# Linear attention on one core: the decay exponent completed by TensorE in PSUM instead of by VectorE in SBUF

### What does this kernel compute?

```python
def step(carry, inp):
    S, z = carry
    q_t, k_t, v_t, beta_t, mix_t, g_t = inp
    beta_eff = jnp.minimum(jax.nn.sigmoid(beta_t) * r, 0.9999)
    outer = jnp.einsum('bhd,bhe->bhde', k_t, v_t).astype(jnp.float32)[:, :, None]
    S = S * beta_eff[..., None, None] + g_t[:, :, None, None, None] * outer
    z = z * beta_eff[..., None] + g_t[:, :, None, None] * k_t[:, :, None, :]
    num = jnp.einsum('bhd,bhjde->bhje', q_t, S)
    denom = jnp.einsum('bhd,bhjd->bhj', q_t, z) + EPS
    w = jax.nn.softmax(mix_t, axis=-1)[..., None]
    y_t = jnp.sum(num / denom[..., None] * w, axis=2)
    return ((S, z), y_t)
```

### What does the change do?

TensorE adds -c_s and the mask in PSUM: `crowsn` holds the negated rows, a product of it with a 0/1 matrix `selr` opens the 512 columns of the bank, the four selector products add c_t, and a product of the identity with the bf16 mask `cmaskb` closes them. ScalarE reads the bank and takes the exponential straight from it. VectorE's four operations a step and their tile are gone, and with them the semaphore `e_used`. ScalarE makes one more copy a pass, and two more constants are loaded. The mask is now added, where a minimum was taken before.

```diff
+        selr, cmaskb = s.sb("dn_selr", [48, 4, 4 * P], BF16), s.sb("dn_cmaskb", [P, 4 * P], BF16)
+        crowsn = s.sb("dn_crowsn", [48, NB * P], BF16)
...
-                    sp.wait_ge(loaded, 16 * 7)
+                    sp.wait_ge(loaded, 16 * 9)
...
                             if n >= 2:
                                 pe.wait_ge(m_done, n - 1)
-                                pe.wait_ge(e_used, n - 1)
+                                pe.wait_ge(d_ready, n - 1)
                             hr = slice(32 * r, 32 * r + 32)
                             for f in range(2):
                                 pe.matmul(ps[:, 4 + n % 2, f * P:(f + 1) * P],
                                           kT[hr, f, bs], qT[hr, f, bs], start=True, stop=True)
+                            pe.matmul(ps[:, 6 + n % 2, :], crowsn[:, bs], selr[:, r, :], start=True, stop=False)
                             for f in range(2):
                                 for j in range(2):
                                     k = 2 * f + j
-                                    mm = pe.matmul(ps[:, 6 + n % 2, k * P:(k + 1) * P], selc[:, f * 8 + j * 4 + r, :],
-                                                   crows[:, bs], start=True, stop=True)
-                            mm.then_inc(ae_psum, 1)
+                                    pe.matmul(ps[:, 6 + n % 2, k * P:(k + 1) * P], selc[:, f * 8 + j * 4 + r, :],
+                                              crows[:, bs], start=False, stop=False, skip_group_check=True)
+                            pe.matmul(ps[:, 6 + n % 2, :], identb[:], cmaskb[:], start=False, stop=True).then_inc(ae_psum, 1)
...
                     act.wait_ge(crows_psum, 1)
-                    act.activation(crows[:], ps[0:48, 7, 0:NB * P // 2].bitcast(BF16), ACT.Copy).then_inc(crows_ready, 1)
+                    crt = ps[0:48, 7, 0:NB * P // 2].bitcast(BF16)
+                    act.activation(crowsn[:], crt, ACT.Copy, scale=-1.0)
+                    act.activation(crows[:], crt, ACT.Copy).then_inc(crows_ready, 1)
                     for n in range(NB * NG):
-                        act.wait_ge(e_used, n + 1)
+                        act.wait_ge(ae_psum, n + 1)
                         if n >= 2:
                             act.wait_ge(m_done, n - 1)
-                        act.activation(Db[:, n % 2], Eb[:, n % 2], ACT.Exp).then_inc(d_ready, 1)
+                        act.activation(Db[:, n % 2].rearrange("p k t -> p (k t)"), ps[:, 6 + n % 2, :], ACT.Exp).then_inc(d_ready, 1)
...
                         if n < NB * NG:
                             b, r = divmod(n, NG)
-                            dve.wait_ge(ae_psum, n + 1)
-                            if n >= 2:
-                                dve.wait_ge(d_ready, n - 1)
-                            for f in range(2):
-                                for j in range(2):
-                                    k, hj = 2 * f + j, 8 * f + 4 * j + r
-                                    op = dve.scalar_tensor_tensor(Eb[:, n % 2, k, :], ps[:, 6 + n % 2, k * P:(k + 1) * P],
-                                                                  cc[:, 0, b, hj:hj + 1], cmask, ALU.subtract, ALU.min)
-                            op.then_inc(e_used, 1)
```

More of the change, by code:

```diff
@@ L323, in deltanet @@
         kdk = s.sb("dn_kdk", [P, NB, 2, 8, 32])
-        Eb, Db, Mb = (s.sb(f"dn_{n}", [P, 2, 4, P]) for n in ("expo", "decay", "masked"))
+        Db, Mb = (s.sb(f"dn_{n}", [P, 2, 4, P]) for n in ("decay", "masked"))
         zt, um = s.sb("dn_zt", [P, 2, 2, 8, E1]), s.sb("dn_um", [P, 2, 2 * 4 * E1])
@@ L332, in deltanet @@
                                      rows[:, 3 * D:3 * D + 40], rows[:, 3 * D + 40:3 * D + 56])
-        tri_le, ones, cmask = masks[:, 0:P], masks[:, P:2 * P], masks[:, 2 * P:3 * P]
+        tri_le, ones = masks[:, 0:P], masks[:, P:2 * P]
         bdmask = masks[:, 3 * P:3 * P + 2 * 4 * E1]
@@ L345, in _ @@
                     for dst, n in ((wqk[:], "dn_wqk"), (wv[:], "dn_wv"), (wout[:], "dn_wout"), (rows[:], "dn_rows"),
-                                   (masks[:], "dn_masks"), (selc[:], "dn_sel"), (identb[:], "identb")):
+                                   (masks[:], "dn_masks"), (selc[:], "dn_sel"), (identb[:], "identb"),
+                                   (selr[:], "dn_selr"), (cmaskb[:], "dn_cmaskb")):
                         sp.dma_start(dst, g.d[n]).then_inc(loaded, 16)
-                    sp.wait_ge(loaded, 16 * 7)
+                    sp.wait_ge(loaded, 16 * 9)
                 @block.vector
@@ L360, in deltanet @@
                  "gates_raw gates_exp mix_shift decay_arg decay_log c_psum c_ready csplit_ready crows_psum crows_ready "
-                 "ec_ready kd_arg kd_ready vg_ready kdk_ready ae_psum e_used m_done d_ready y_psum z_psum "
+                 "ec_ready kd_arg kd_ready vg_ready kdk_ready ae_psum m_done d_ready y_psum z_psum "
                  "z_used u_psum um_ready s_ready comb_done y_read yT_psum yT_ready out_psum out_sum closed xnb_ready hb_ready").split()
@@ L365, in deltanet @@
          gates_raw, gates_exp, mix_shift, decay_arg, decay_log, c_psum, c_ready, csplit_ready, crows_psum, crows_ready,
-         ec_ready, kd_arg, kd_ready, vg_ready, kdk_ready, ae_psum, e_used, m_done, d_ready, y_psum, z_psum,
+         ec_ready, kd_arg, kd_ready, vg_ready, kdk_ready, ae_psum, m_done, d_ready, y_psum, z_psum,
          z_used, u_psum, um_ready, s_ready, comb_done, y_read, yT_psum, yT_ready, out_psum, out_sum, closed, xnb_ready, hb_ready) = (
@@ L2509, in lay_out @@
     o["dn_sel"] = sel.astype(mybir.dt.np(BF16))
+    selr = np.zeros((48, 4, 4, P), np.float32)
+    for r in range(4):
+        for n in range(4):
+            selr[(n // 2) * 8 + (n % 2) * 4 + r::16, r, n] = 1.0
+    o["dn_selr"] = selr.reshape(48, 4, 4 * P).astype(mybir.dt.np(BF16))
+    o["dn_cmaskb"] = np.concatenate([cm] * 4, 1).astype(mybir.dt.np(BF16))
     extra_layouts(a, o, rep, kxn)
```

### Where does the old version spend its time?

The page is one execution under the profiler, slowest core; times in us unless marked ns, Lnnn a source line. Parts: engine busy times, 40 slices in busy tenths (PEclk is TensorE's granted clock), DMA queues, the critical chain, the costliest instruction groups (busy, mean ns, idle before and its releaser), DMA issues. The chain is left out here.

```text
span 4077.5 us, 46344 instructions
## 1 busy us (share of the span) xinstructions
PE 2622.2 (64%) x13636; PEld 2029.1 (50%) x13636; DVE 1957.2 (48%) x5115; ACT 964.4 (24%) x2074; POOL 964.7 (24%) x824
## 2 busy tenths in 40 slices
PE   0368889883489976199997232230888536479993
PEld 0246677662245545188886122220777424257772
DVE  8456666667666644101011577770222245245554
ACT  0122221221346641022221111110222101034441
POOL 0011111110100012400001200004111347768883
PEclk9976665556779986599998555665999856789997
DMA  6010000001354400444445100007444573478887
GB/s 244 8 34 0 0 0 0 0 0 43 68 68 58 60 8 0 169 157 158 178 158 193 56 8 8 8 15 278 171 165 168 188 289 126 159 135 151 149 149 176
DMA packets 252354, 408.16 MB, mean 100 GB/s; under 512 B 73516, under 2 KB 200568, under 8 KB 238376
## 3 DMA queue, kind: packets, MB, share of 16 engines
q1 hardware_dynamic: 199976, 316.75, 25.4%
q0 software_dynamic: 52224, 89.56, 10.0%
HBM read 259.69 MB, written 146.23 MB: 100 GB/s over the span
## 5 line engine op out<-in xcount | busy, mean ns | idle before, releaser
L1893 POOL DMA_INDIRECT scr_acc<-me_y,me_ids x224 | 348.9, 1558 | 96.9 <-issue 52.0
L1053 DVE TENSOR_REDUCE ah_max<-banks 128x1 f32<-128x640 f32 (+4 forms) x224 | 208.1, 953 | 119.4 <-PE banks L942 119.1
L2176 PE MATMUL banks<-eg_xT,eg_w 128*128 128x256 f32 x1024 | 234.3, 388 | 6.8 <-DVE eg_xT L2209 3.5
L1793 PE MATMUL banks<-me_w_all,me_xT 128*128 x896 | 231.8, 381 | 0.3 <-issue 0.3
L2188 PE MATMUL banks<-eg_w,eg_hT 128*128 128x256 f32 x1024 | 225.6, 379 | 0.0
L1034 ACT ACTIVATE ah_probs<-banks 128x512 f32<-128x512 f32 x336 | 191.5, 596 | 131.6 <-PE banks L973 80.0
L2050 POOL DMA_INDIRECT l_tc_y<-scr_y_slots,l_pos x96 | 93.2, 971 | 545.9 <-PEq L2039 517.3
L2176 PEld LDWEIGHTS banks<-eg_xT,eg_w 128*128 128x128 f32 x1024 | 199.2, 195 | 37.3 <-issue 9.1
L1646 POOL DMA_INDIRECT scr_rows<-me_rows,rg_pos x192 | 184.8, 963 | 106.8 <-issue 61.7
L2188 PEld LDWEIGHTS banks<-eg_w,eg_hT 128*128 128x128 f32 x1024 | 192.7, 190 | 25.2
L2199 ACT ACTIVATE eg_hT<-banks,eg_w 128x256 f32<-128x256 f32 x256 | 121.2, 473 | 295.9 <-PE banks L2176 295.9
(11 more groups left out here) (528 smaller groups left out, 5637.9 us busy)
## 6 DMA issues: line engine op xcount, KB each, us to landing
ec_w<-in_m_w SPq DMA_DIRECT2D x36, 1282.0 KB, 6.1
eg_w<-in_m_w SPq DMA_DIRECT2D x36, 1028.0 KB, 5.1
eg_w<-in_m_w SPq DMA_DIRECT2D x36, 1024.0 KB, 7.1
me_x<-scr_rows SPq DMA_DIRECT2D x224, 146.0 KB
scr_slots<-ssm_zeros SPq DMA_DIRECT2D x5, 4096.0 KB
ec_x<-scr_slots SPq DMA_DIRECT2D x40, 512.0 KB, 6.5
me_w_all<-in_m_w SPq DMA_DIRECT2D x4, 3072.0 KB, 24.2
eg_x<-scr_slots SPq DMA_DIRECT2D x40, 256.0 KB, 6.9
```

The source lines that it names most:

```text
L1053: dve.tensor_reduce(mx[:, G % 2, qc, heads[0]:heads[0] + k], src, AX_X, ALU.max).then_inc(pair_free[n % 2], 1)
L1793: mm = pe.matmul(ps[:, 2 + i % 2, 0:2 * P], xT[:, i % 3, d], w, start=(d == 0), stop=(d == DC - 1))
L1893: pool.indirect_dma_start(g.scr_acc[i % NACC], at, y[:, i % YRING], None, compute_op=ALU.add).then_inc(added[i % NACC], 16)
L2176: mm = pe.matmul(ps[:, k % 4, 0:TS], wA[:, i % AHEAD, d * F + f * P:d * F + (f + 1) * P], xT[:, i % 2, d, :], start=(d == 0), stop=(d == D ...
```

### How long did it take before?

| | before |
|---|---|
| time, median of three | 4082.99 us |
| the profiled execution: its time, and its span | 4079.29 us, 4077.5 us |
| busy, share of the span: TensorE, VectorE, ScalarE, GpSimd | 64%, 48%, 24%, 24% |
| mean granted clock of TensorE over the span | 0.771 |
| first and last start of an L623 operation | 277.6 us, 910.1 us |
| L623, VectorE, 128x128: number, mean of one | 384, 344 ns |
| L529, ScalarE, 128x512: number, mean of one | 96, 630 ns |

### What was predicted before the run?

The prediction took TensorE at 1.2 GHz to bound the linear attention's step loop. Products +72 us, earlier pass starts -7 us and constant loads +1 us gave +66 us: 4148 us, range 4040 to 4165 us.

### Faster or slower?

Change in run time: +0.92%.

| | before | after |
|---|---|---|
| time, median | 4082.19 us (4080.82 to 4083.83, four runs) | 4121.82 us (4109.76 to 4125.12, four runs) |
| ratio to before, 95% interval | | 1.0092 (1.0071 to 1.0112) |
| the profiled execution: its time, and its span | 4079.29 us, 4077.5 us | 4125.12 us, 4123.4 us |
| busy: TensorE, VectorE, ScalarE | 2622.2, 1957.2, 964.4 us | 2669.4, 1853.7, 963.3 us |

The change makes the kernel 0.9% slower, by about 40 us. VectorE lost 103.5 us of work, and TensorE gained 47.2 us.

What follows compares the result with a forecast made beforehand.

Steps and rivals of the forecast that it cites:

- the term of 72 us: Linear attention step loops: two new TensorE products cost 0.86 us in 14 of each pass's 16 steps, 84 steps, 72 us.
- The 0.86 us: Each plain step: two new bf16 products of 512 columns on TensorE at 1.2 GHz, 0.43 us each.
- The worth of VectorE's relief: Linear attention passes: without four VectorE operations a step, pass starts come 1.1 us earlier, 7 us over six passes.
- the start of each pass: After the layernorm, where TensorE waits for VectorE's first masked tile: 1.1 us earlier, 7 us over six passes.
- work beside the path: Step loop: the four VectorE operations removed per step lie off TensorE's path; 7 us gained only at pass starts.
- The second copy of the rows on ScalarE: Each pass: ScalarE's extra 0.59 us copy ends inside the wait for the layernorm, adding nothing to the sum.
- The 1 us for two more constants: Constant loads: two more of them cost about 1 us in all.
- The clock: Step loop: denser streams raise TensorE to 2.4 GHz, kernel near 3960 us; chance of faster by over 0.2%: 0.26.

### Why the prediction came out as it did

The change took four VectorE operations out of each step of the linear attention and gave TensorE two bf16 products of 512 columns instead. The forecast was 4148 us, 66 us slower; 4121.82 us was measured, 40 us slower, inside the range of 4040 to 4165 us.

**The main cause.** TensorE sets the pace of the step loop at a granted clock of 0.50 (1.2 GHz), and the two products lie in its stream. The plain step went from 3.52 to 4.20 us and the clock stayed at 0.50. With the two products left out and everything else of the change kept, the kernel took 4064.72 us (0.9968 of before, where after has 1.0092), and its six passes were 54.9 us shorter than those of after; so the products cost 55 us (51 us by the ratios). That TensorE's stream sets the time and the products are paid in it was right in the forecast.

**The price of the products was too high: the term of 72 us (84 steps of 0.86 us) measured 55 us.** The 0.86 us itself nearly stands in the trace: the group of products that forms the exponent grew by 0.84 us. The failed step is that nothing else of the step would move. The f32 group behind it, which takes the masked tile into the values, became 0.16 us shorter, since its first weight load, open before, now runs under the mask product. The forecast took this step's other groups as fixed. How well a load is hidden depends on the rows and on the length of the product ahead of it. With the mask product (128 rows) ahead of the four selectors (48 rows, 128 columns each), the plain step was 4.60 us and the kernel took 4150.83 us. With the same order and all these products filled with zeros to 128 rows, the step at the same clock was 4.19 us. With 128 rows and the long mask product last, it was 4.09 us.

**The worth of VectorE's relief was too low: 7 us forecast, 12 us measured.** The forecast counted only the start of each pass, where it was right: 1.1 us a pass forecast, 1.21 us in the trace. It called the rest work beside the path. In the kernel before, at six places of each pass, VectorE finished an operation just as TensorE came to need it (415.00 for a load at 415.12; 420.51 for 420.56). No wait is listed there, but the weight load could not run ahead, and each cost 0.20 us. The measured 12 us are the six passes without VectorE's operations and without the products, 669.1 us against 681.3 us. Without VectorE's four operations the step with the state's update took 5.29 us instead of 5.49 us. With the products in place (the mask product ahead of the selectors) the same relief was worth 20 us, 758.0 us against 777.9 us. The six places and the starts make 14.5 us in both; what each number has less or more lies ahead of the step loops. The two misses pull the same way, 17 and 5 us of the 26 us between forecast and result.

**The small terms.** The second copy of the rows on ScalarE cost nothing that shows. The 1 us for two more constants was 0.4 us: the first copy of `dn_yT` ahead of the first pass started at 239.5 instead of 239.1 us.

**The clock.** The forecast named it as the strongest way to the other side, at near 3960 us. It did not happen in the kernel after, but either of two small changes to it was enough. With the mask product made twice, more work and nothing else, the clock reached 1.00 in parts of every pass and the kernel took 4076.43 us. With the products of the exponent on 128 rows instead of 48, zeros in the rest, it took 3985.32 us, with steps of 2.21 us at 1.00 and of 4.09 us at 0.50. The forecast leaned on the loop of the kernel before, which shows the higher clock in no part. That was true of the rows and still a poor guide to how far off the rise was.

### What carries over to other kernels?

When TensorE fills its time at a granted clock of 0.50, work moved to it from an engine with slack is paid at that clock, here 55 us against 12 us gained (20 us with the products in place). Before the products are blamed, try whether denser ones lift the clock: zeros to fill 48 rows up to 128 turned a change that cost 40 us into one that gained 94 us. An operation that ends just before TensorE needs it is no wait in the profile, and can still cost the weight load its lead.

### What did the runs show of the hardware?

- A weight load of TensorE ran under the product ahead of it where both used the same rows, and stood open where the number of rows changed. At a clock of 0.50: 48 to 48 rows, the next product starts 0.40 us after one of 512 columns; 48 to 128 rows, 0.54 us; 128 to 128 rows, 0.40 to 0.43 us. With all products of that group on 128 rows three open loads closed and the step fell from 4.60 to 4.19 us. With the long product last among them, so that it stands ahead of the f32 loads, the step was 4.09 us. In the Trainium skill, page "TensorE: Matmul & The Clock Gate", section "The mechanism", a weight load overlaps with running products only when the row group differs, or when it goes to the background weight buffer. In these traces loads overlapped on the very same rows, so differing row groups were not needed; which buffer a load went to, no run here shows.
- A TensorE that the profile calls busy all the time neither reached nor kept the higher clock by that alone. In the kernel before it was busy for ten microseconds in ten (760 to 770 us), and the clock stayed at 0.50 in all six step loops. With the mask product made twice the clock fell inside the first step loop while TensorE was busy for 4.00 us of 4.00 (316 to 320 us, mean granted clock 0.62). In the Trainium skill, the same page, section "Loop structure matters more than you think", matmuls that stay back to back stay warm. The second of these rows does not agree, and the measurement decides.
- More work gave less time: 512 more columns in each step took the kernel from 1.0092 to 1.0004 of the time before, through the clock.
- The same columns on more rows, with zeros, took it from 1.0092 to 0.9762 of the time before. The rows and the open load of 0.11 us a step changed together; a run that changes one of the two was not made.
